# Second products of a mixture of experts turned round: weights still, activations moving with 512 columns

## The diff under test

From the second quarter (quarter 1) to unit 11 of the last one, 44 units in all, the second products keep `W2` still, split into two float32r parts, and move 512 tokens. For that the hidden values are split as well: ScalarE writes the activation back into its PSUM slot, copies it rounded into `hh`, and VectorE subtracts that from the slot into `hl`; only then is the slot free. The result has the width on its partitions and the tokens in its columns, so the gates can't be a scalar of a partition: they go through DRAM and come back as a row on all 128 partitions. VectorE multiplies the result of a whole expert with it and adds it to `sumT`; at the end of a quarter TensorE transposes the sum. The weights are split on GpSimd during quarter 0. The second products run two units behind the first ones. The steps of `ahead` are two places earlier. The last four units and quarter 0 go the old way, the last four with one PSUM sum per expert.

```diff
+class WideExperts(Experts):
+
+
+    def __init__(self, mem, *args, **named):
+        super().__init__(mem, "f", *args, **named)
+        self.w2_split, self.hi_done, self.lo_done, self.z_mm, self.gated_sb, self.z_sb, self.zT_mm, self.g_out, self.bias_sb = (
+            mem.sem("f_" + s) for s in ("w2_split", "hi", "lo", "z_mm", "gated", "z_sb", "zT_mm", "g_out", "bias_sb"))
+        self.g_in = [mem.sem(f"f_g_in{u}") for u in range(4)]
+
+    def wide(self, k):
+        return 16 <= k < 60
+
+    def gates_out(self, sp, q, scratch):
+        mem = self.mem
+        sp.wait_ge(self.gT_sb, q + self.turn + 1)
+        sp.dma_start(scratch[q - 1], mem.gatesT[0:8, :]).then_inc(self.g_out, 16)
+        sp.wait_ge(self.g_out, 16 * q)
+        for e in range(8 if q < 3 else 6):
+            c = 8 * (q - 1) + e
+            wait(sp, self.gated_sb, c - 3)
+            sp.dma_start(mem.gate_rows[:, c % 4, :], scratch[q - 1, e:e + 1, :].broadcast_to([P, 512])).then_inc(self.g_in[c % 4], 16)
+
+    def split_out(self, g, n):
+        mem = self.mem
+        g.tensor_copy(mem.W2h[:, n, :, :], mem.W2[:, n, :, :]).then_inc(self.w2_split, 1)
+        g.wait_ge(self.w2_split, 2 * n + 1)
+        g.tensor_tensor(mem.W2l[:, n, :, :], mem.W2[:, n, :, :], mem.W2h[:, n, :, :].bitcast(F32),
+                        ALU.subtract).then_inc(self.w2_split, 1)
+
+    def pe_step(self, pe, q, n):
+        mem, k = self.mem, q * self.UNITS + n
+        if q < self.QUARTERS:
+            if q == 0:
+                pe.wait_ge(self.w_split, 2 * (n + 4 * self.turn) + 2)
+            if n == 0:
+                pe.wait_ge(self.low_sb, q + self.turn + 1)
+            wait(pe, self.h_sb, k - 1 + self.units)
+            if self.wide(k - 2):
+                pe.wait_ge(self.lo_done, k - 2 - 16 + 1)
+            for h in range(2):
+                half, out = slice(h * P, (h + 1) * P), self.H[:, (k + self.flip) % 2, h, :]
+                pe.matmul(out, mem.W1h[:, n, half], mem.xh[:, q % 2, :], start=True, stop=False)
+                pe.matmul(out, mem.W1l[:, n, half], mem.xh[:, q % 2, :], start=False, stop=False)
+                last = pe.matmul(out, mem.W1h[:, n, half], mem.xl[:, q % 2, :], start=False, stop=True)
+            last.then_inc(self.h_mm, 1)
+        if self.wide(k - 2):
+            self.pe_wide(pe, k - 2)
+        if k in (35, 51, 63):
+            self.pe_sum_across(pe, k // 16 - (k != 63))
+        if k and not self.wide(k - 1):
+            self.pe_plain(pe, k - 1)
+
+    def pe_wide(self, pe, j):
+        mem, unit, i = self.mem, j % 16, j - 16
+        slot, c = i % 3, i // 2
+        z = self.Y[:, c % 2, :]
+        if i % 2 == 0:
+            pe.wait_ge(self.acc_done, 16 + self.units)
+            wait(pe, self.gated_sb, c - 1)
+        pe.wait_ge(self.lo_done, i + 1)
+        if j < 32:
+            pe.wait_ge(self.w2_split, 2 * unit + 2)
+        for h in range(2):
+            opens, closes = i % 2 == 0 and h == 0, i % 2 == 1 and h == 1
+            pe.matmul(z, mem.W2h[:, unit, h, :], mem.hh[:, slot, h, :], start=opens, stop=False)
+            pe.matmul(z, mem.W2l[:, unit, h, :], mem.hh[:, slot, h, :], start=False, stop=False)
+            last = pe.matmul(z, mem.W2h[:, unit, h, :], mem.hl[:, slot, h, :], start=False, stop=closes)
+        last.then_inc(self.z_mm, 1)
+
+    def pe_sum_across(self, pe, q):
+        pe.wait_ge(self.z_sb, q)
+        pe.wait_ge(self.logits_out, min(q + 2, 4) + self.turn)
+        pe.wait_ge(self.bias_sb, min(q + 2, 4))
+        for u in range(4):
+            last = pe.transpose(self.ps[:, 6, u * P:(u + 1) * P], mem_rows(self.mem.sumT, q)[:, u * P:(u + 1) * P], self.mem.ident[:])
+        last.then_inc(self.zT_mm, 1)
+
+    def pe_bias(self, pe, q):
+        if q == 0:
+            return super().pe_bias(pe, q)
+        pe.wait_ge(self.gT_sb, q + self.turn + 1)
+        pe.wait_ge(self.logits_out, q + self.turn + 1)
+        pe.matmul(self.ps[:, 6, :], self.b2, self.mem.gatesT[0:8, :], start=True, stop=True).then_inc(self.b_mm, 1)
+
+    def pe_plain(self, pe, j):
+        mem, unit = self.mem, j % 16
+        pe.wait_ge(self.h_sb, j + 1 + self.units)
+        if j < 16:
+            wait(pe, self.acc_done, j - 1 + self.units)
+            bank, opens, closes = j % 2, True, True
+        else:
+            bank, opens, closes = 0 if j < 62 else 1, j % 2 == 0, j % 2 == 1
+            if opens:
+                pe.wait_ge(self.gated_sb, 21 if j < 62 else 22)
+        for t in range(4):
+            for h in range(2):
+                last = pe.matmul(self.Y[:, bank, t * P:(t + 1) * P], self.hidden[:, j % 2, h, t * P:(t + 1) * P],
+                                 mem.W2[:, unit, h, :], start=opens and t == 0 and h == 0, stop=closes and t == 3 and h == 1)
+        last.then_inc(self.y_mm, 1)
+
+    def act_step(self, a, q, n):
+        mem, k = self.mem, q * self.UNITS + n
+        a.wait_ge(self.h_mm, k + 1 + self.units)
+        H, wide, i = self.H[:, (k + self.flip) % 2, :, :], self.wide(k), k - 16
+        if not wide:
+            wait(a, self.y_mm, (k - 1 if k < 16 else k - 45) + self.units)
+        for h in range(2):
+            last = a.activation(H[:, h, :] if wide else self.hidden[:, k % 2, h, :], H[:, h, :], self.func, bias=self.bias_of(n, h))
+        last.then_inc(self.h_sb, 1)
+        if wide:
+            a.wait_ge(self.h_sb, k + 1 + self.units)
+            if i == 0:
+                a.wait_ge(self.w2_split, 24)
+                a.wait_ge(self.y_mm, 15 + self.units)
+            wait(a, self.z_mm, i - 2)
+            a.copy(mem.hh[:, i % 3, :, :], H).then_inc(self.hi_done, 1)
+
+    def act_gates(self, a, q):
+        if q > 1:
+            a.wait_ge(self.g_out, 16 * (q - 1))
+        super().act_gates(a, q)
+
+    def vector_step(self, v, q, n):
+        mem, k = self.mem, q * self.UNITS + n
+        if 1 <= k <= 16:
+            self.vector_sum(v, k - 1)
+        if self.wide(k - 2) and k % 2 == 1:
+            self.vector_gate(v, (k - 18) // 2)
+        if k == 63:
+            self.vector_open(v, 3)
+            self.vector_sum(v, 61)
+        if k == 64:
+            self.vector_sum(v, 63)
+        if self.wide(k):
+            i = k - 16
+            v.wait_ge(self.hi_done, i + 1)
+            wait(v, self.z_mm, i - 2)
+            v.tensor_tensor(mem.hl[:, i % 3, :, :], self.H[:, (k + self.flip) % 2, :, :], mem.hh[:, i % 3, :, :].bitcast(F32),
+                            ALU.subtract).then_inc(self.lo_done, 1)
+
+    def vector_gate(self, v, c):
+        mem, q, e = self.mem, 1 + c // 8, c % 8
+        total = mem_rows(mem.sumT, q)
+        v.wait_ge(self.z_mm, 2 * c + 2)
+        v.wait_ge(self.g_in[c % 4], 16 * (c // 4 + 1))
+        v.tensor_tensor(mem.gated, self.Y[:, c % 2, :], mem.gate_rows[:, c % 4, :], ALU.mult).then_inc(self.gated_sb, 1)
+        v.wait_ge(self.gated_sb, c + 1)
+        last = v.tensor_tensor(total, total, mem.gated, ALU.add)
+        if e == 7 or c == 21:
+            last.then_inc(self.z_sb, 1)
+
+    def vector_bias(self, v, q):
+        v.wait_ge(self.b_mm, q + self.turn + 1)
+        wait(v, self.zT_mm, q - 2)
+        v.tensor_copy(mem_rows(self.mem.sumT, q), self.ps[:, 6, :]).then_inc(self.bias_sb, 1)
+
+    def vector_sum(self, v, j):
+        q, unit, late = j // 16, j % 16, j >= 16
+        acc = self.quarter(self.acc, q)
+        v.wait_ge(self.y_mm, (j - 43 if late else j + 1) + self.units)
+        v.wait_ge(self.acc_ready, q + self.turn + 1)
+        wait(v, self.acc_done, (16 + (j - 61) // 2 if late else j) + self.units)
+        bank, gate = (0 if j < 62 else 1) if late else j % 2, unit // 2
+        for t in range(4):
+            last = v.scalar_tensor_tensor(out=acc[:, t, :], in0=self.Y[:, bank, t * P:(t + 1) * P],
+                                          scalar=self.gates(q)[:, t, gate:gate + 1], in1=acc[:, t, :],
+                                          op0=ALU.mult, op1=ALU.add)
+        last.then_inc(self.acc_done, 1)
+
+    def vector_open(self, v, q):
+        flat = [self.quarter(x, q).rearrange("p t d -> p (t d)") for x in (self.acc, self.rest)]
+        v.wait_ge(self.zT_mm, q)
+        v.tensor_tensor(flat[0], self.ps[:, 6, :], flat[1], ALU.add).then_inc(self.acc_ready, 1)
+
+
+def mem_rows(sums, q):
+
+    return sums[:, q % 2, :]
+
...
-def experts_after_mamba(mem, before, norms, x_all, xm, x2, w, at, w1_of, w2_of, bias_of, hidden, out, out_done, x_done):
+def experts_after_mamba(mem, before, norms, x_all, xm, x2, w, at, w1_of, w2_of, bias_of, hidden, out, out_done, x_done, scratch):
 
 
     ps = mem.ps
     residual, plain, mixed, into, after = (QuarterNorm(mem, f"f_ln{i}", mem.norms[i], like) for i, like in enumerate(norms))
-    ex = Experts(mem, "f", 8, 2, False, None, w["b2_1"][:], w["router1"][:], ACT.Silu, bias_of, xm, into, hidden,
+    ex = WideExperts(mem, 8, 2, False, None, w["b2_1"][:], w["router1"][:], ACT.Silu, bias_of, xm, into, hidden,
```

(96 more changed lines are left out.)

## The program it belongs to

```python
x = res + n + (n @ mix_w + mix_b)            # D = 128
n = layer_norm(x, g2, be2)
probs = softmax(flat @ router_w)             # E = 8
topw, topi = top_k(probs, 2)
combine = sum(one_hot(topi, E) * topw[..., None], axis=1)
h = silu(einsum('td,edf->tef', flat, w1) + b1)    # F = 512
y = einsum('tef,efd->ted', h, w2) + b2
return res + einsum('te,ted->td', combine, y)
```

## Where the time went without the edit

| what | value |
|---|---|
| median of 3 runs | 1160.95 us (1160.7 to 1162.14) |
| profiled execution, its span | 1160.02 us, 1158.3 us |
| busy in the span: PE, PEld, DVE, ACT, POOL | 1076.7, 915.9, 770.6, 652.7, 438.0 us |
| busy from 1000 to 1040 us: PE, DVE, ACT, POOL | 40.00, 23.43, 20.66, 4.95 us |
| granted clock from 1000 to 1040 us | 1.00 of full speed |
| second mixture's loads of activation tables on ACT, mean of one | 1283 ns |

### Profiler output for the unedited kernel

The page is one execution under the profiler, slowest core; times in us unless marked ns, Lnnn a source line. Parts: engine busy times, 40 slices in busy tenths (PEclk is TensorE's granted clock), DMA queues, the critical chain, the costliest instruction groups (busy, mean ns, idle before and its releaser), DMA issues.

```text
span 1158.3 us, 22537 instructions
## 1 busy us (share of the span) xinstructions
PE 1076.7 (93%) x7970; PEld 915.9 (79%) x7970; DVE 770.6 (67%) x2293; ACT 652.7 (56%) x1290; POOL 438.0 (38%) x479
## 2 busy tenths in 40 slices
PE   4899999995699999999999999999998789999996
PEld 3677777774699999998778878877887679999996
DVE  3777777772355545464788888888888765655544
ACT  3677777781234343554667667766775335354532
POOL 4455555552240331050563464465345251202000
PEclk9899999998699999999999999999999899999999
DMA  3200000001210000000000002000000020000000
GB/s 87 73 2 0 0 0 0 0 1 37 64 46 1 1 1 29 1 28 1 1 1 29 1 1 64 1 1 1 1 28 2 1 64 19 1 10 1 10 1 19
DMA packets 23641, 18.36 MB, mean 16 GB/s; under 512 B 3416, under 2 KB 22400, under 8 KB 23552
## 3 DMA queue, kind: packets, MB, share of 16 engines
q1 hardware_dynamic: 23552, 17.19, 5.0%
HBM read 16.13 MB, written 1.05 MB: 15 GB/s over the span
## 4 chain that ended last, share of the span: by engine, by line
PE 56%; DVE 8%; ACT 7%; issue 4%; POOL 1%; POOLq 0%; DVEq 0%; ACTq 0%
PE ps L598 18%; PE ps L588 5%; PE ps L590 5%; PE ps L589 5%; PE ps L1288 3%; PE ps L756 3%; PE ps L1289 3%; PE ps L1290 3%; DVE m_M L1495 2%; PE ps L1337 2%; PE ps L1264 2%; PE ps L1241 1%; ACT m_xn L1422 1%; ACT L1440 1%; ACT L1412 1%
## 5 line engine op out<-in xcount | busy, mean ns | idle before, releaser
L702 DVE SCALAR_TENSOR_TENSOR tokens_a<-ps,gates,tokens_a 128x128 f32<-128x128 f32 x512 | 144.1, 344 | 198.3 <-PE ps L598 197.7
L300 POOL TENSOR_TENSOR probs<-probs,rden 128x1024 f32<-128x1024 f32 x64 | 121.2, 1894 | 112.7 <-DVE rden L277 112.7
L458 POOL TENSOR_TENSOR norm<-norm,neg_half 128x4 f32<-128x4 f32 x28 | 28.5, 1016 | 314.4 <-DVE norm L454 314.4
L628 ACT ACTIVATE tokens_b<-ps,cols 128x512 f32<-128x512 f32 x128 | 81.0, 683 | 116.6 <-PE ps L590 116.5
L628 ACT ACTIVATE f_hidden<-ps,cols 128x512 f32<-128x512 f32 x128 | 80.9, 683 | 109.1 <-PE ps L590 109.0
L598 PEld LDWEIGHTS ps<-W,f_hidden 128*128 128x128 f32 x1024 | 123.8, 191 | 9.3 <-ACT f_hidden L628 4.4
L598 PEld LDWEIGHTS ps<-W,tokens_b 128*128 128x128 f32 x1024 | 124.1, 192 | 5.1
L598 PE MATMUL ps<-W,f_hidden 128*128 128x128 f32 x1024 | 124.5, 275 | 3.6 <-DVE tokens_a L702 3.6
L598 PE MATMUL ps<-W,tokens_b 128*128 128x128 f32 x1024 | 124.7, 275 | 0.0
L226 ACT ACTIVATE probs<-ps,nm 128x256 f32<-128x256 f32 x256 | 118.1, 481 | 9.3 <-DVE nm L267 9.2
L588 PE MATMUL ps<-high,W1h 128*128 128x512 f32 x256 | 112.4, 439 | 0.0
(11 more groups left out here) (246 smaller groups left out, 2505.9 us busy)
## 6 DMA issues: line engine op xcount, KB each, us to landing
W<-in_L_ffn_w_dram SPq DMA_DIRECT2D x64, 128.0 KB, 2.3
m_cw<-in_L_attn_conv_w_dram SPq DMA_DIRECT2D x4, 768.0 KB, 3.9
in_all<-in_L_attn_in_w_dram SPq DMA_DIRECT2D x1, 1288.0 KB, 7.8
x_all<-in_L_attn_X_dram SPq DMA_DIRECT2D x4, 256.0 KB, 3.9
out_dram<-x_all SPq DMA_DIRECT2D x3, 256.0 KB, 2.3
probs<-in_L_attn_Wq_dram SPq DMA_DIRECT2D x1, 512.0 KB, 5.0
Wpost<-in_L_attn_Wpost_dram SPq DMA_DIRECT2D x4, 128.0 KB, 5.1
out_all<-in_L_attn_out_w_dram SPq DMA_DIRECT2D x1, 512.0 KB, 9.3
```

The costliest lines, as they stand in the source:

```text
L300: g.tensor_tensor(slot, slot, rden[:, j1 % 4, :].rearrange("p (w o) -> p w o", o=1).broadcast_to([P, W, 256]), ALU.mult).then_inc(s["n_rea ...
L628: last = a.activation(self.hidden[:, k % 2, h, :], self.H[:, (k + self.flip) % 2, h, :], self.func, bias=self.bias_of(n, h))
L702: last = v.scalar_tensor_tensor(out=acc[:, t, :], in0=self.Y[:, j % 2, t * P:(t + 1) * P], scalar=self.gates(of)[:, t, gate:gate + 1], in1 ...
```

## On the chip

New time over old: 1.0123, so slower.

The changed kernel took 1175.32 us (median of 4 runs, 1174.24 to 1177.35) against 1161.08 us for the kernel before: ratio 1.0123, 95% interval 1.0106 to 1.0141.

The account below looks back on a forecast made before the run. TensorE alone was taken to set the pace in the second mixture. Gain, stops in quarters 1 and 2, quarter 3 and filling with transposes: -19 + 19 + 3 + 2.5, about 5 us slower: 1165 us, range 1148 to 1177.

Parts of the forecast that it names:

- TensorE's unit: Second mixture: six second products of 512 columns take 1.36 us, so the unit falls from 3.16 to 2.72 us.
- takes that slack: Chain on two PSUM slots: 5.2 us against TensorE's 5.44 leaves 0.25 us, used by the gate product before every second subtraction.
- 19 us to give: Second mixture: the shorter unit on TensorE, over 44 units, would give back 19 us.
- stops of TensorE: VectorE or ScalarE work for neighbouring quarters stops TensorE: 9 to 10 us each in quarters 1 and 2, 3 in quarter 3.
- the predicted mechanism: Two PSUM slots stay taken through copy and subtraction, so VectorE's lumps of 1 to 3.4 us stop TensorE.
- the prediction's sum: Whole kernel: -19 + 19 + 3 + 2.5, about 5 us slower.
- The last stretch: Quarter 3: 3 us of stops against 5 to give; filling the chain and transposing the sums cost 2 to 3 us.

## Afterwards

### Why the direction was right and the size was not

The prediction said that TensorE's unit falls from 3.16 to 2.72 us. It did: 2.72 us, or 2.90 us where the gate product stands ahead of the subtraction, which was foreseen as "takes that slack". The 44 units of the new, wide form had 19 us to give.

It said that each of quarters 1 and 2 would lose 9 to 10 us to stops of TensorE. The stops in the trace are 10.3 us (2.1, 3.2 and 4.0 at the three hand-overs, 1.1 at a slot) and 8.8 us (1.2, 3.2 and 4.0, and 0.5 at a slot). The size of this term held, and in part by luck, since the mechanism held only in part. The prediction put all the stops on the two PSUM slots, where the first products wait for the subtraction. In the trace 17.5 of these 19.1 us are waits of TensorE's own transposes for VectorE, at the hand-overs to the next quarter, and 1.6 us waits for a slot. A slot was not free either during 11.6 of the 17.5 us; the rest is the hand-overs alone. With two units of room at the hand-overs the slots' waits in these two quarters are 11.0 us, which is what the predicted mechanism costs by itself, and not 19.

The main cause of the loss is that VectorE's work for the next quarter comes too late for TensorE, at the places that the change gave it. The change asked for the steps two places earlier, all but VectorE's part of the first hand-over, which stayed where it was. That put the first hand-over one unit behind VectorE's part in place of three, and it laid the steps for the next quarter on the same places as the closing norm of the last one. Besides, VectorE's unit now ends with a subtraction that waits for ScalarE's copy. With the old places put back for quarters 1 to 3 and nothing else changed the kernel took 1163.9 us in place of 1175.3; with the steps placed so that each hand-over has two units of room it took 1160.8 us, and the waits at the hand-overs fell from 22.7 to 1.0 us. In the kernel before the earlier places cost only 4 us (1164.0 against 1160.3). The two placements can be told apart in the profiled executions, by the start of unit 18 (counted from 0, 16 to a quarter), the first one in which wide second products run:

| kernel | up to unit 18 | from unit 18 to the end |
|---|---|---|
| before | 992.6 us | 165.7 us |
| changed | 997.0 us | 178.6 us |
| changed, old places | 996.3 us | 166.1 us |
| changed, two units of room | 991.8 us | 167.9 us |
| the same, slot freed after the activation | 989.6 us | 158.9 us |

In the wide part the old places do as well as two units of room, though they leave one unit at two of the hand-overs; what the second unit of room adds lies in quarter 0.

The slots are a second cause, behind the first. With the room given their waits grew from 2.8 to 12.2 us, and freeing the slot after the activation took the kernel on to 1151.3 us. That is 10 of the 19 us; 5.6 us of waits for the subtraction are left, now ahead of the second products. Freeing the slot without the room made it 1179.2 us.

What the prediction's sum left out is the step that failed, and it can be read stretch by stretch, from one transpose of the gates to the next, in the two traces:

| stretch | before | after | difference |
|---|---|---|---|
| to the gates of quarter 1, places made equal | 975.1 us | 980.05 us | +4.9 us |
| quarter 1 | 55.1 us | 61.3 us | +6.2 us |
| quarter 2 | 55.1 us | 61.6 us | +6.5 us |
| from there to the end, places made equal | 73.0 us | 72.7 us | -0.3 us |

(The places are two units of 3.16 us earlier after the change: 981.46 - 6.32 and 66.7 + 6.32.) The stretch called quarter 1 has four units of the old form, one without second products and eleven wide ones, so 11 x 0.44 + 1.80 = 6.6 us were to be won and 6.2 were lost: 12.8 us have to be found. They are 10.3 of stops, 1.7 of clock, and about 0.15 for each of four stops beyond its recorded length, since the product ahead of it is recorded to its end and the next one would have begun before that. In quarter 2 it is 7.0 + 6.5 = 13.5: 8.8 of stops, 3.4 of clock, 0.6 for four stops, and 0.5 for the transposes of the sum and one slot that came free 0.18 us late.

Two terms were missing. One is the granted clock. It was 1.00 throughout before the change; behind the stops it falls to half, and (1 - clock) x 5 us over the windows gives 1.7 us in quarter 0, 1.7 in quarter 1, 3.4 in quarter 2 and 1.7 in the last stretch, at most 8.5 us in all. The Trainium skill, "TensorE: Matmul & The Clock Gate", section "HAM oscillation — how this bites in real kernels", describes the same thing from a kernel that waits for DMA: idle stretches between bursts make TensorE start at the low clock again, and half of the time spent there is lost. The trace agrees: products follow each other at 0.43 us behind a 3.99 us stop and at 0.227 us elsewhere.

The other is quarter 0, which the prediction had free of loss. It has no wide products, but it already has the early places. These two lines are the kernel before and the changed one, at the first transposes for quarter 1:

```profile
951.19 2.02 PE L598 MATMUL ps<-W,f_hidden 128*128 128x128 f32 x16 [1.80 <-DVE tokens_a L702]
...
949.00 1.11 PE L1092 MATMUL ps<-ident,stage_a 128*128 128x128 f32 x4 [4.14 <-DVE stage_a L484]
```

The changed kernel's transposes stood for 4.14 us. The kernel before waited 1.80 us there, for a gated sum, and the changed one no longer did. The gates waited 0.86 us more. With the clock that is 4.9 us.

The last stretch came out as forecast, near zero (-0.3 us), with 1.7 us of low clock in it that the forecast did not have. The forecast was about 5 us slower. The two terms that it left out add 4.9 us in quarter 0 and 5.1 us of clock in quarters 1 and 2; that makes 15.5 of the 17.3 us of the profiled execution, and the rest lies in the small terms of the ledger.

### What to carry to other kernels

When an engine's step gets longer, look at every place where another engine asks for what that engine does beside its step. A hand-over that had a margin of one short unit turns into a stop of all that is issued behind it, even if the work on the slower engine still fits. When such steps are moved, look at what else the slower engine is given at the new places: here putting them back was worth 11 us, and two units of room at every hand-over 14 us. Price a stop of TensorE of 3 to 4 us with the low clock behind it: each of the five here cost about 1.7 us more. Shorter ones are not safe: a stop of 1.98 us in the kernel with two units of room had the low clock behind it, another of the same length had not, and with the old places stops of 2.7 us had none. Expect also that a wait taken away shows the next one: a wait is booked where it ends last, so look when the other thing that the engine needs came free, and judge by the time and not by the wait that went.

### What was not expected of the hardware

One tiny VectorE operation took 1.28 us in quarters 1 and 2 of the changed kernel. The timeline has it beside an addition on GpSimd:

```profile
1035.20 1.29 POOL L1199 TENSOR_TENSOR x_all<-x_all,tokens_a 128x512 f32<-128x512 f32 x1 [14.38 <-DVE tokens_a L463]
...
1035.26 1.28 DVE L670 TENSOR_TENSOR r_equal<-r_logits,best 128x32 f32<-128x32 f32 x1
...
1036.58 0.19 DVE L671 TENSOR_REDUCE r_small<-r_above 128x4 f32<-128x32 f32 x1
```

Before the change, and with the room given, the same operation took 0.19 us. It starts with the addition and ends with it. The Trainium skill, "SBUF — State Buffer", section "Terms", says that VectorE and GpSimd share a port pair that one of them holds for a whole instruction while the other is blocked; this row agrees with it. A sum of two SBUF tiles on VectorE (L875) beside the same addition at 1149.78 took 1.29 us in place of 0.69, while subtractions that read PSUM kept their 1.22 us beside it. The 1.1 us lie in the chain that the gates come from, just ahead of a 3.99 us stop. With the old places the operation does not meet the addition and takes 0.19 us again, and the stop is 2.71 us at the same distance of one unit. Other steps moved too in that run, so how much of these 1.3 us the meeting cost stays open.

Nor was it expected that a freed slot can gain nothing. With the slot freed after the activation and the hand-overs left at one unit, the slot waits of 2.8 us went and the waits at the hand-overs grew by 4.8 us. By the same windows of 5 us the low clock took at most 17 us, against 8.5 in the changed kernel, and the time was 1179.2 us against 1175.3.
